# Attention scores of a vision block from the 32 rows of one key head, two heads at a time

## The chip, the cores and the metric

One core of one Trainium2 chip runs the whole program. The metric is the device time of one execution in microseconds. The kernel before took 289.92 us (median of 3 runs, 289.75 to 291.29).

## The reference

Sixteen images are cut into 36 patches each, embedded to 256 values, and get a class token in front: 592 tokens. Then comes one transformer block: layer norm, attention with 16 query heads that share 4 key and value heads (16 values each, q and k normalised and rotated by position), a projection and a residual; then layer norm and a mixture of 8 experts (two chosen for each token) beside one shared expert. The part around the change, cut to what matters:

```python
k = jnp.repeat(k, n_rep, axis=1)            # each of 4 key heads serves 4 query heads
scores = jnp.einsum('bhqd,bhkd->bhqk', q, k) * scale
scores = jnp.where(mask[None, None], scores, -jnp.inf)
attn = jax.nn.softmax(scores, axis=-1)
y = jnp.einsum('bhqk,bhkd->bhqd', attn, v)
```

## The kernel before

Tokens are taken in 6 groups of 3 images (T = 111 tokens). Numbers are split into a high and a low part (fp32r each), and products are made of three matmuls (high x high, high x low, low x high), so that fp32's precision is kept at one pass per matmul.

For each group, PE transposes q and k (step `heads_t`, line 915), and ACT copies them to `qT` and `kT` (step `heads_copy`, line 540). Both have 128 partitions: 32 rows for each of the 4 key heads j, the 16 high and the 16 low parts of q one under the other. `qT` has 4 x 111 = 444 columns, the four query heads that share a key head. `kT` has two halves: the high part of k twice (for q's high and low), and the low part twice.

A score step n = 4 g + j (24 of them) makes the 111 x 444 scores of group g and key head j in one PSUM bank, of which there are SCORES = 3, taken in turn. Before the change it multiplies all 128 rows of `qT` by `k_own`, a copy of `kT` in which only the 32 rows of head j are not zero. `k_own` has two buffers, cleared once by GpSimd (line 387), and is filled by four DVE copies of 32 rows for each group (step `spread_k`, line 743). A third matmul with the identity adds the mask. The code is at lines 917 to 931, its matmuls are in `product`, line 818.

ACT takes exp of the bank (line 545) into one of DEEP = 4 buffers, and a value step n (line 942) multiplies it by 32 columns of v (16 values, a one for the sum, zeros). That product is in plain fp32, two matmuls in the profile, and lands on PSUM partitions 32 j to 32 j + 31. So exp n waits for score n and value n - 4, a score n for exp n - 3 (its bank), and value n for exp n. Then come `o_copy` (ACT), `out_t` (PE, line 952), `attend` (DVE), `attn_t`, `attn_high`, `attn_low`, `project`, the residual, the second layer norm, `ffn_t` (line 999), and the router's `logits`.

The order of the work on each engine is not written out by hand: `schedule()` gives each step a time (group g's steps at 4 g + t slots of 1.2 us, scores, exps and values at n + t, from the tables `PAIR` and `ATTENTION`), sorts them all, and each engine walks this one list and issues its own steps in that order. Every engine's queue is in order, so a step that waits holds all steps behind it on its engine. On PE the list runs in this part: score 0, 1, 2, heads_t 4, score 3, 4, value 0, score 5, value 1, score 6, value 2, score 7, heads_t 5, value 3, score 8, and so on, score n + 5 behind value n, with out_t, attn_t, project, ffn_t and logits of the groups in between. After the attention the experts' products follow (lines 818 and 837) in a loop to the end.

Of the kernel before, what the change touches and what calls it, by code (L numbers as in the profile page):

```python
# [9 lines left out]
F32R = mybir.dt.float32r  # L10
# [4 lines left out]
P = 128  # L15
# [9 lines left out]
T = PER_GROUP * SEQ  # L25
GROUPS = -(-BATCH // PER_GROUP)
PADDED = GROUPS * T
HEADS, KV, D = 16, 4, 16
REP = HEADS // KV
QKV = HID + 2 * KV * D  # L30
WIDE = 2 * D
# [16 lines left out]
SCORES = 3  # L48
# [4 lines left out]
def later(i, v, n):  # L53
# [16 lines left out]
PAIR = {  # L70
    "score": -2.16, "exp": -0.35, "value": 2.76}
ATTENTION = {
    "spread_k": -5.24, "split_w": 4.00, "o_copy": 5.96, "out_t": 7.12, "attend": 7.41, "attn_t": 10.35,
    "attn_high": 10.82, "attn_low": 10.96, "project": 12.33, "residual": 13.65, "ln2_root": 14.84,
    "ln2_apply": 15.73, "ffn_t": 19.39, "ffn_high": 20.04, "ffn_low": 20.91, "logits": 22.14,
    "read_logits": 22.26, "compare": 22.62, "rank": 23.10}
# [36 lines left out]
def vit_block(nc, x, clsrows, w_tok, w_qkv, w_proj, w_gate, beta, w_exp, w_sh, rope, mask, ident,  # L113
              before, c_dram, out):
    with ExitStack() as ctx:
        def sb(name, shape, dt=F32):
            return ctx.enter_context(nc.sbuf_tensor(name, shape, dt))

        def sem(name):
            return ctx.enter_context(nc.semaphore(name))  # L120
# [18 lines left out]
        mask_r = sb("mask_r", [T, REP, T], F32R)  # L139
        id_r = sb("id_r", [T, T], F32R)  # L140
# [34 lines left out]
        heads = sb("heads", [T, HEADS + 2 * KV, WIDE])  # L175
        v_one = sb("v_one", [T, GROUPS, KV, WIDE])
        kT = [sb(f"kT{g}", [P, 2, T], F32R) for g in range(GROUPS)]
        k_own = [sb(f"k_own{i}", [P, KV, 2, T], F32R) for i in range(2)]

        attn_ffn = [sb(f"attn_ffn{i}", [P, REP * T]) for i in range(DEEP)]  # L180
        probs = [t[0:T].rearrange("p (r t) -> p r t", r=REP) for t in attn_ffn]
# [31 lines left out]
        qT = [w_lo[1][:, g * REP * T:(g + 1) * REP * T] for g in range(GROUPS)]  # L213
# [23 lines left out]
        ps_score = [banks[i][0:T, 0:REP * T] for i in range(SCORES)]  # L237
# [54 lines left out]
        heads_l = sem("heads_l")  # L292
        heads_ps = sem("heads_ps")
        zeroed = sem("zeroed")
        k_ready = sem("k_ready")
        qT_ready = sem("qT_ready")
        kT_ready = sem("kT_ready")
        score_ps = sem("score_ps")
        exp_ready = sem("exp_ready")
# [76 lines left out]
        @block.gpsimd  # L376
        def _(pool):
            steps = [0]

            def settle(ins):  # L380

                steps[0] += 1
                ins.then_inc(pool_step, 1)
                pool.wait_ge(pool_step, steps[0])

            for i in range(2):
                pool.memset(k_own[i][:].bitcast(mybir.dt.uint32), 0).then_inc(zeroed, 1)
            pool.memset(minus_half[:], -0.5).then_inc(zeroed, 1)
            pool.wait_ge(zeroed, 3)

            pool.dma_start(before_sb[:], before).then_inc(d_late, 16)
            pool.dma_start(beta_sb[:], beta.partition_broadcast(T)).then_inc(d_late, 16)
            for step, g in ORDER:
                if step == "x_low":
                    pool.wait_ge(xs_hi, g + 1)
                    if g >= XBUF:
                        pool.wait_ge(embedded, g - XBUF + 1)
                    nc.gpsimd.tensor_tensor(x_lo[g % XBUF], xraw[:, g], x_hi[g % XBUF].bitcast(F32),
                                            ALU.subtract).then_inc(xs_lo, 1)
                elif step == "turn":  # L400
                    if g == 0:
                        pool.wait_ge(d_rope, 16)
                    pool.wait_ge(qkn_ready, g + 1)
                    if g >= 2:
                        pool.wait_ge(heads_l, g - 1)
                    nc.gpsimd.tensor_tensor(rot[g % 2][:], qkn[:], cos_sb[:, None, :].broadcast_to([T, HEADS + KV, D]),
                                            ALU.mult)
                    nc.gpsimd.tensor_tensor(
                        turned[g % 2][:, :, 0:D // 2], qkn[:, :, D // 2:D],
                        sin_sb[:, None, 0:D // 2].broadcast_to([T, HEADS + KV, D // 2]), ALU.mult)  # L410
                    nc.gpsimd.tensor_tensor(
                        turned[g % 2][:, :, D // 2:D], qkn[:, :, 0:D // 2],
                        sin_sb[:, None, D // 2:D].broadcast_to([T, HEADS + KV, D // 2]),
                        ALU.mult).then_inc(turned_ready, 1)
                elif step == "ln2_root":

                    pool.wait_ge(ln2_stats, g + 1)
                    nc.gpsimd.tensor_scalar(deviation[:, 1, g:g + 1], moments[:, 1, g, 1:2], LN_EPS, None,
                                            ALU.add).then_inc(variance_eps, 1)
                    pool.wait_ge(variance_eps, g + 1)  # L420
                    nc.gpsimd.tensor_tensor(rstd[:, 1, g:g + 1], deviation[:, 1, g:g + 1], minus_half[:],
                                            ALU.pow).then_inc(ln2_root, 1)
                elif step == "rank":

                    if g == 0:
                        pool.wait_ge(d_late, 32)
                    pool.wait_ge(compared, g + 1)
                    settle(nc.gpsimd.tensor_tensor(equal[:], equal[:], before_sb[:], ALU.mult))
                    settle(nc.gpsimd.tensor_tensor(greater[:], greater[:], equal[:], ALU.add))
                    settle(nc.gpsimd.tensor_tensor(greater[:, :, 0:4], greater[:, :, 0:4], greater[:, :, 4:8], ALU.add))  # L430
                    settle(nc.gpsimd.tensor_tensor(greater[:, :, 0:2], greater[:, :, 0:2], greater[:, :, 2:4], ALU.add))
                    nc.gpsimd.tensor_tensor(rank[:, g], greater[:, :, 0], greater[:, :, 1], ALU.add).then_inc(ranked, 1)
                elif step == "route":

                    pool.wait_ge(ranked, GROUPS)
                    settle(nc.gpsimd.tensor_scalar(chosen[:], rank[:], TOP - 0.5, None, ALU.is_lt))
                    pool.wait_ge(tanh_ready, 1)
                    settle(nc.gpsimd.tensor_scalar(sigm[:], half_tanh[:], 0.5, 0.5, ALU.mult, ALU.add))
                    nc.gpsimd.tensor_tensor(coef[:], chosen[:], sigm[:], ALU.mult).then_inc(coef_ready, 1)
# [155 lines left out]
        def _(dve):  # L595
# [75 lines left out]
            for step, g in ORDER:  # L671
# [53 lines left out]
                elif step == "heads_low":  # L725
# [4 lines left out]
                    h4 = heads[:, HEADS:HEADS + KV].rearrange("p j (two d) -> p j two d", two=2)  # L730
                    nc.vector.tensor_tensor(k4, rot[g % 2][:, HEADS:HEADS + KV, None, :].broadcast_to([T, KV, 2, D]),  # L731
                                            h4, ALU.subtract).then_inc(heads_l, 1)
                elif step == "spread_k":


                    dve.wait_ge(kT_ready, g + 1)
                    if g == 0:
                        dve.wait_ge(zeroed, 2)
                    if g >= 2:
                        dve.wait_ge(score_ps, KV * (g - 1))  # L740
                    for j in range(KV):
                        rows = slice(WIDE * j, WIDE * (j + 1))
                        last = nc.vector.tensor_copy(k_own[g % 2][rows, j], kT[g][rows])  # L743
                    last.then_inc(k_ready, 1)
                elif step == "attend":
                    dve.wait_ge(out_ps, g + 1)
                    o4 = ps_out.rearrange("p (h w) -> p h w", w=WIDE)
# [66 lines left out]
        def _(pe):  # L814
            def product(dst, pairs):

                for i, (left, right) in enumerate(pairs):
                    last = nc.tensor.matmul(dst, left, right, start=(i == 0), stop=(i == len(pairs) - 1))  # L818
                return last
# [51 lines left out]
            for step, g in ORDER:  # L871
                if step == "embed_a":
# [5 lines left out]
                    for n, (left, right) in enumerate(embed_pairs(g)[:3 * KF // 2]):  # L878
                        nc.tensor.matmul(ps_embed[g % 2], left, right, start=(n == 0), stop=False,  # L879
                                         skip_group_check=True)  # L880
                elif step == "embed_b":
# [3 lines left out]
                    for n, (left, right) in enumerate(rest):  # L885
                        last = nc.tensor.matmul(ps_embed[g % 2], left, right, start=False,  # L886
                                                stop=(n == len(rest) - 1), skip_group_check=True)
                    last.then_inc(embedded, 1)
                elif step == "norm_t":
# [3 lines left out]
                    for k in range(KH):  # L893
                        last = nc.tensor.transpose(ps_xnT[:, k * T:(k + 1) * T], xn[:, k * P:(k + 1) * P],
                                                   id_sb[0:T, 0:T])
# [10 lines left out]
                elif step == "heads_t":  # L906
# [5 lines left out]
                    for b in range(REP + 2):  # L912
                        dst = ps_qT if b < REP else ps_kT
                        at = (b % REP) * T
                        last = nc.tensor.transpose(dst[:, at:at + T], blocks[:, b], id_sb[0:T, 0:T])  # L915
                    last.then_inc(heads_ps, 1)
                elif step == "score":
                    if g == 0:
                        pe.wait_ge(mask_ready, 1)
                        pe.wait_ge(h_ready, GROUPS)  # L920
# [1 line left out]
                        pe.wait_ge(xnT_l, GROUPS)  # L922
                    if g % KV == 0:
                        pe.wait_ge(qT_ready, g // KV + 1)
                        pe.wait_ge(k_ready, g // KV + 1)
                    if g >= SCORES:
                        pe.wait_ge(exp_ready, g - SCORES + 1)
                    k_, q_ = k_own[g // KV % 2], qT[g // KV]
                    product(ps_score[g % SCORES],
                            [(k_[:, g % KV, half], q_) for half in range(2)] +  # L930
                            [(id_r[:], mask_r[:].rearrange("p r t -> p (r t)"))]).then_inc(score_ps, 1)
                elif step == "value":
                    group, j = g // KV, g % KV
                    if g == 0:
# [3 lines left out]
                    if j == 0 and group >= 2:  # L938
# [5 lines left out]
                                     stop=True).then_inc(value_ps, 1)  # L944
                elif step == "out_t":
# [5 lines left out]
                    for r in range(REP):  # L951
                        last = nc.tensor.transpose(ps_out[:, r * P:(r + 1) * P], oT[:, r * T:(r + 1) * T], id_sb[:])  # L952
# [140 lines left out]
```

## Time and profile before

| | |
|---|---|
| median of 3 runs | 289.92 us |
| span of the profiled execution, first to last instruction (the page gives no other time of it) | 288.5 us |
| mean granted TensorE clock | 0.984 |
| PE matmuls busy | 266.0 us, 92% |
| DVE busy | 186.7 us, 65% |
| ACT busy | 139.0 us, 48% |
| GpSimd busy | 39.9 us, 14% |
| DMA, mean over the span | 73 GB/s |

PE is TensorE's matmul, PEld its weight load, which can run beside matmuls, DVE VectorE, ACT ScalarE, POOL GpSimd. The span covers the profiled instructions, the time of a run also what lies around them. Busy times of PE count overlapping matmuls once; a matmul's printed duration includes its way through the array, so that the distance between two starts tells what one costs in a row of them. The chain of waits follows the last instruction back to the start, at each step to what released it.

### The profile page before, as it was taken

How to read it: one execution, taken by the hardware profiler on the slowest of the kernel's cores; microseconds unless marked ns; L12 is line 12 of the kernel's file. 1: busy time of each engine (PE TensorE's matmuls, PEld its weight loads, DVE VectorE, ACT ScalarE, POOL GpSimd, SP SyncE). 2: the span in 40 equal slices, each digit the busy share in tenths (PEclk: the TensorE clock that was granted, in tenths of full speed). 3: DMA queues.
4: the chain of work that ended last, by engine and by line, in shares of the span. 5: the costliest groups of instructions: out<-in, count | busy, mean ns of one | idle time of the engine just before them, and what ended most of it. 6: DMA issues, size and time to landing. Idle time of an engine off the chain costs nothing.

```text
span 288.5 us, 5132 instructions
## 1 busy us (share of the span) xinstructions
PE 266.0 (92%) x1762; PEld 237.5 (82%) x1762; DVE 186.7 (65%) x444; ACT 139.0 (48%) x314; POOL 39.9 (14%) x78
## 2 busy tenths in 40 slices
PE   0878848999999999999999999999999999999994
PEld 0768736444554898999999999999999999999993
DVE  2389996334445756458767777677587677776552
ACT  5364646543444436345445445455354454454342
POOL 6195352001002563000000000000000000000000
PEclk9999995999999999999999999999999999999998
DMA  7990000000001400960140320500501400000002
GB/s 246 318 385 12 1 1 0 2 0 0 0 2 25 195 2 3 307 250 2 26 193 3 116 105 1 210 9 0 218 0 27 191 0 0 0 0 2 0 0 84
DMA packets 4294, 21.18 MB, mean 73 GB/s; under 512 B 815, under 2 KB 1582, under 8 KB 2998
## 3 DMA queue, kind: packets, MB, share of 16 engines
q1 hardware_dynamic: 4214, 20.95, 20.1%
q8 instruction: 9, 0.15, 0.2%
q0 software_dynamic: 64, 0.03, 0.1%
q14 instruction: 7, 0.06, 0.1%
HBM read 20.35 MB, written 0.63 MB: 73 GB/s over the span
## 4 chain that ended last, share of the span: by engine, by line
PE 83%; DVE 10%; DMA 2%; issue 2%; POOL 1%; ACT 1%; SPq 1%; POOLq 0%; DVEq 0%; ACTq 0%
PE bank L818 49%; PE bank L837 20%; PE bank L942 7%; DMA id_sb<-ident_in 2%; PE bank L879 2%; PE bank L886 1%; DVE heads L727 1%; DVE k_own L743 1%; PE bank L983 1%; DVE xn L619 1%; PE bank L915 1%; DVE heads L731 1%; PE bank L952 1%; DVE small_lo L679 1%; DVE stats L688 0%
## 5 line engine op out<-in xcount | busy, mean ns | idle before, releaser
L818 PE MATMUL bank<-x_hi,w_hi 128*128 128x296 f32 x288 | 87.0, 302 | 0.1
L818 PE MATMUL bank<-x_hi,w_lo 128*128 128x296 f32 x288 | 86.5, 301 | 0.0
L818 PE MATMUL bank<-x_lo,w_hi 128*128 128x296 f32 x288 | 86.3, 300 | 0.0
L463 ACT ACTIVATE attn_ffn<-bank 128x296 f32<-128x296 f32 x72 | 30.1, 418 | 65.0 <-PE bank L818 65.0
L818 PEld LDWEIGHTS bank<-x_hi,w_hi 128*128 128x128 f32 x288 | 54.4, 189 | 0.4 <-DVE biased L781 0.4
L818 PEld LDWEIGHTS bank<-x_lo,w_hi 128*128 128x128 f32 x288 | 54.6, 190 | 0.0
L818 PEld LDWEIGHTS bank<-x_hi,w_lo 128*128 128x128 f32 x288 | 54.5, 189 | 0.0
L645 DVE TENSOR_TENSOR attn_ffn<-bank,early_late 128x296 f32<-128x296 f32 x64 | 29.8, 466 | 24.7 <-PE bank L818 24.7
L444 ACT ACTIVATE split_hi<-mid 128x296 fp32r<-128x296 f32 x72 | 32.3, 450 | 24.6 <-DVE mid L650 19.0
L837 PE MATMUL bank<-split_hi,w_hi 128*128 128x296 f32 x144 | 43.3, 301 | 0.5 <-DVE split_lo L659 0.5
L837 PE MATMUL bank<-split_hi,w_lo 128*128 128x296 f32 x144 | 43.1, 299 | 0.0
L837 PE MATMUL bank<-split_lo,w_hi 128*128 128x296 f32 x144 | 43.1, 299 | 0.0
L659 DVE TENSOR_TENSOR split_lo<-mid,split_hi 128x296 fp32r<-128x296 f32 x72 | 33.4, 464 | 14.2 <-ACT split_hi L444 14.2
L625 DVE TENSOR_TENSOR w_lo<-wraw,w_hi 128x512 fp32r<-128x512 f32 x54 | 37.2, 690 | 5.1 <-ACT w_hi L444 4.8
L444 ACT ACTIVATE w_hi<-wraw 128x512 fp32r<-128x512 f32 x54 | 33.6, 624 | 3.3 <-PE bank L837 3.3
L650 DVE TENSOR_TENSOR mid<-attn_ffn 128x296 f32<-128x296 f32 x64 | 29.9, 468 | 6.7 <-DVE attn_ffn L645 1.0
L837 PEld LDWEIGHTS bank<-split_hi,w_hi 128*128 128x128 f32 x144 | 27.2, 189 | 0.7 <-DVE split_lo L659 0.7
L837 PEld LDWEIGHTS bank<-split_lo,w_hi 128*128 128x128 f32 x144 | 27.4, 190 | 0.0
L837 PEld LDWEIGHTS bank<-split_hi,w_lo 128*128 128x128 f32 x144 | 27.1, 188 | 0.0
L942 PE MATMUL bank<-attn_ffn,v_one 111*32 111x444 f32 x48 | 21.5, 548 | 0.0
L818 PEld LDWEIGHTS bank<-w_lo,k_own 128*111 128x111 f32 x48 | 7.6, 193 | 15.2 <-issue 11.3
L545 ACT ACTIVATE attn_ffn<-bank 111x444 f32<-111x444 f32 x24 | 12.7, 540 | 15.3 <-PE bank L942 15.3
(135 smaller groups left out, 323.8 us busy)
## 6 DMA issues: line engine op xcount, KB each, us to landing
wraw<-w_exp_in SPq DMA_DIRECT2D x8, 1536.0 KB, 6.5
early_late<-coef_scratch SPq DMA_DIRECT2D x1, 2072.0 KB, 9.9
early_late<-x_in SPq DMA_DIRECT2D x6, 333.0 KB, 6.4
wraw<-w_sh_in SPq DMA_DIRECT2D x1, 1536.0 KB, 9.6
small_raw<-w_tok_in SPq DMA_DIRECT2D x2, 384.0 KB, 4.2
out_dram<-small_raw SPq DMA_DIRECT2D x2, 296.0 KB, 2.6
small_raw<-w_qkv_in SPq DMA_DIRECT2D x1, 384.0 KB, 6.4
early_late<-coef_scratch SPq DMA_DIRECT2D x1, 296.0 KB, 4.8
```

Source lines behind the costliest of these rows:

```text
L444: return nc.scalar.activation(dst, src, ACT.Copy)
L463: nc.scalar.activation(silu[v % 2], ps_gate[v % 2], ACT.Silu).then_inc(silu_ready, 1)
L545: nc.scalar.activation(probs[g % DEEP].rearrange("p r t -> p (r t)"), ps_score[g % SCORES], ACT.Exp, scale=SCALE).then_inc(exp_ready, 1)
L619: nc.vector.tensor_scalar(dst, h_all[:, g], moments[:, which, g, 0:1], rstd[:, which, g:g + 1], ALU.subtract, ALU.mult).then_inc(ready, 1)
L625: nc.vector.tensor_tensor(w_lo[b][:, at], wraw[b][:, at], w_hi[b][:, at].bitcast(F32), ALU.subtract).then_inc(we_lo, 1)
L645: nc.vector.tensor_tensor(upc[v % 2], ps_up[v % 2], cbc[:, e, c * HALF:(c + 1) * HALF], ALU.mult).then_inc(up_read, 1)
L650: nc.vector.tensor_tensor(mid[v % 2][:], upc[v % 2], silu[v % 2], ALU.mult).then_inc(mid_ready, 1)
L659: nc.vector.tensor_tensor(mid_lo[v % HBUF], mid[v % 2][:], mid_hi[v % HBUF].bitcast(F32), ALU.subtract).then_inc(mid_l, 1)
L818: last = nc.tensor.matmul(dst, left, right, start=(i == 0), stop=(i == len(pairs) - 1))
L837: last = nc.tensor.matmul(ps_y[c][hid], down(w[b], m, hid), h[v % HBUF], start=False, stop=False, skip_group_check=True)
L879: nc.tensor.matmul(ps_embed[g % 2], left, right, start=(n == 0), stop=False, skip_group_check=True)
L942: nc.tensor.matmul(ps_value[group % 2][WIDE * j:WIDE * (j + 1), :], v_one[:, group, j], probs[g % DEEP].rearrange("p r t -> p (r t)"), sta ...
```

## The change

The copy `k_own`, its clearing, its step `spread_k` and its semaphore are taken out. A score step multiplies only the 32 rows of its head in `kT` and `qT`. Scores are issued for two n at a time, at the place of the even one: the first half of `kT` for n and n + 1, the second half for both, then the two masks. Both heads' matmuls are in different rows of the array and go to different banks. A pair waits for the bank of its second score, so for exp n - 2, where score n waited for exp n - 3. Odd n issue nothing.

```diff
 ATTENTION = {
-    "spread_k": -5.24, "split_w": 4.00, "o_copy": 5.96, "out_t": 7.12, "attend": 7.41, "attn_t": 10.35,
+    "split_w": 4.00, "o_copy": 5.96, "out_t": 7.12, "attend": 7.41, "attn_t": 10.35,
-        k_own = [sb(f"k_own{i}", [P, KV, 2, T], F32R) for i in range(2)]
...
-            for i in range(2):
-                pool.memset(k_own[i][:].bitcast(mybir.dt.uint32), 0).then_inc(zeroed, 1)
             pool.memset(minus_half[:], -0.5).then_inc(zeroed, 1)
-            pool.wait_ge(zeroed, 3)
+            pool.wait_ge(zeroed, 1)
...
-                elif step == "spread_k":
-                    dve.wait_ge(kT_ready, g + 1)
-                    if g == 0:
-                        dve.wait_ge(zeroed, 2)
-                    if g >= 2:
-                        dve.wait_ge(score_ps, KV * (g - 1))
-                    for j in range(KV):
-                        rows = slice(WIDE * j, WIDE * (j + 1))
-                        last = nc.vector.tensor_copy(k_own[g % 2][rows, j], kT[g][rows])
-                    last.then_inc(k_ready, 1)
...
-                elif step == "score":
+                elif step == "score" and g % 2 == 0:
...
                     if g % KV == 0:
                         pe.wait_ge(qT_ready, g // KV + 1)
-                        pe.wait_ge(k_ready, g // KV + 1)
-                    if g >= SCORES:
-                        pe.wait_ge(exp_ready, g - SCORES + 1)
-                    k_, q_ = k_own[g // KV % 2], qT[g // KV]
-                    product(ps_score[g % SCORES],
-                            [(k_[:, g % KV, half], q_) for half in range(2)] +
-                            [(id_r[:], mask_r[:].rearrange("p r t -> p (r t)"))]).then_inc(score_ps, 1)
+                        pe.wait_ge(kT_ready, g // KV + 1)
+                    if g + 1 >= SCORES:
+                        pe.wait_ge(exp_ready, g + 1 - SCORES + 1)
+                    for half in range(2):
+                        for n in (g, g + 1):
+                            rows = slice(WIDE * (n % KV), WIDE * (n % KV + 1))
+                            nc.tensor.matmul(ps_score[n % SCORES], kT[n // KV][rows, half], qT[n // KV][rows],
+                                             start=(half == 0), stop=False, skip_group_check=True)
+                    for n in (g, g + 1):
+                        nc.tensor.matmul(ps_score[n % SCORES], id_r[:], mask_r[:].rearrange("p r t -> p (r t)"),
+                                         start=False, stop=True, skip_group_check=True).then_inc(score_ps, 1)
```

## Rows read from the trace of the kernel before

**Rows 1.** Stretches: length; PE, PEld, DVE, ACT, POOL busy; clock, DMA share, GB/s.

```profile
40.00:45.00 5.00, 2.60 (x13) 2.12 (x14) 4.88 (x14) 2.82 (x9) 2.64 (x4) 0.88 0.00 0
...
50.00:55.00 5.00, 5.00 (x16) 1.58 (x15) 2.16 (x7) 2.34 (x6) 0.00 (x0) 0.93 0.01 3
55.00:60.00 5.00, 5.00 (x24) 2.74 (x25) 1.07 (x4) 3.36 (x7) 0.00 (x0) 1.00 0.00 0
...
120.00:288.00 168.00, 164.54 (x1195) 164.06 (x1193) 116.03 (x242) 81.23 (x179) 0.00 (x0) 0.99 0.18 68
```

**Rows 2.** Chain of waits by time: start us, us, what.

```profile
50.77 0.86 PE bank L942 x2
51.63 0.78 PE bank L818 x3
```

**Rows 3.** Timeline of PE, one score and value: start us, us, then the instruction.

```profile
51.56 0.45 PE L818 MATMUL bank<-w_lo,k_own 128*111 128x444 f32 x1
...
51.85 0.36 PE L818 MATMUL bank<-w_lo,k_own 128*111 128x444 f32 x1
52.05 0.36 PE L818 MATMUL bank<-mask_r,id_r 111*111 111x444 f32 x1
...
52.34 0.93 PE L942 MATMUL bank<-attn_ffn,v_one 111*32 111x444 f32 x2
```

**Rows 4.** Timeline of PE, values 22 and 23 and what follows.

```profile
92.50 0.57 PE L942 MATMUL bank<-attn_ffn,v_one 111*32 111x444 f32 x2
...
92.90 0.54 PE L942 MATMUL bank<-attn_ffn,v_one 111*32 111x444 f32 x2
...
93.37 0.26 PE L818 MATMUL bank<-small_hi,x_hi 128*111 128x8 f32 x1
```

**Rows 5.** Timeline of ACT, the exp behind value 1 at 52.34.

```profile
53.37 0.54 ACT L545 ACTIVATE attn_ffn<-bank 111x444 f32<-111x444 f32 x1 [0.58 <-PE bank L942]
```

**Rows 6.** Timeline of PE at the attention's start, 41 to 49 us.

```profile
41.44 0.79 PE L915 MATMUL bank<-id_sb,heads 111*128 111x111 f32 x6 [1.54 <-DVE heads L731]
43.19 0.63 PE L818 MATMUL bank<-w_lo,k_own 128*111 128x444 f32 x2 [0.96 <-DVE k_own L743]
...
43.87 0.94 PE L818 MATMUL bank<-w_lo,k_own 128*111 128x444 f32 x2
...
44.98 0.94 PE L818 MATMUL bank<-w_lo,k_own 128*111 128x444 f32 x2
...
47.17 1.37 PE L915 MATMUL bank<-id_sb,heads 111*128 111x111 f32 x6 [0.88 <-DVE heads L731]
```

**Rows 7.** Timeline of DVE in the same stretch.

```profile
41.71 1.33 DVE L743 CAST k_own<-kT 32x222 fp32r<-32x222 f32 x4
...
44.28 2.18 DVE L743 CAST k_own<-kT 32x222 fp32r<-32x222 f32 x4
...
46.83 0.28 DVE L731 TENSOR_TENSOR heads<-rot,heads 111x128 f32<-111x128 f32 x1
```

**Rows 8.** Instructions on tile k_own: ns min/median/max, first and last start.

```profile
L743 DVE CAST k_own<-kT x24: 254/268/886, 41.7 to 72.2; 32x222 fp32r<-32x222 f32 x24
L387 POOL MEMSET k_own<- x2: 837/837/837, 0.7 to 1.5; 128x888 uint32 x2
```

**Rows 9.** Timeline of ACT, 42 to 50 us.

```profile
42.94 0.23 ACT L444 ACTIVATE v_one<-bank 111x64 f32<-111x64 f32 x1
43.68 0.62 ACT L444 ACTIVATE heads<-rot 111x256 fp32r<-111x256 f32 x2 [0.51 <-DVE rot L724]
44.31 1.28 ACT L545 ACT_TABLE_LOAD   x1
45.61 0.97 ACT L545 ACTIVATE attn_ffn<-bank 111x444 f32<-111x444 f32 x2
...
49.26 0.98 ACT L545 ACTIVATE attn_ffn<-bank 111x444 f32<-111x444 f32 x2
```

**Rows 10.** Chain of waits at the program's start.

```profile
2.55 6.00 DMA id_sb<-ident_in
```

More of the change, by code:

```diff
@@ L294, in vit_block @@
         zeroed = sem("zeroed")
-        k_ready = sem("k_ready")
         qT_ready = sem("qT_ready")
```

## The prediction, made before the changed kernel was run

> **What bounds the kernel now.** I read the busy time by stretch first. From 50 us TensorE (PE) is busy without a gap, at a granted clock of 1.00 (2.4 GHz) from 55 us, and in the experts' stretch 120 to 288 us it is busy for 164.5 of 168 us; there nothing of the change runs, so that stretch only moves as a whole. Two earlier stretches are different: at 40 to 45 us PE is busy for half the time and VectorE (DVE) for 4.88 of 5 us, and the clock falls to 1.2 GHz at about 43.8 us (0.88 in that stretch) and comes back at about 50.7 us (0.93 in 50 to 55) [rows 1]. The chain of waits for the attention then has PE alone in it, in alternation: a value step (0.86 us, line 942) and a score step (0.78 us, line 818, three matmuls) [rows 2]. So a score costs what PE spends on it, and in front of about 50 us what DVE, ScalarE (ACT) and the order of PE's queue allow.
>
> Inside one score: its first key matmul starts at 51.56, the second at 51.85, the mask's at 52.05, the next value's at 52.34 [rows 3]. A matmul of 444 columns that follows another in the same layout costs 0.20 us; where the layout changes (value's 32 columns to the full array and back) it costs 0.09 us more: 0.29 + 0.20 + 0.29 = 0.78.
>
> **The change part by part.**
>
> *The pair of scores.* Before, two scores are 2 x 0.78 = 1.56 us and two values 1.72. After, a pair has four key matmuls of 32 rows and two masks. No row shows two row tiles at once. The nearest is line 942: values 22 and 23 alone stand next to each other in PE's order, write different 32 columns of the array, and their four passes start as 92.50 (two), 92.90 (two), with the next work at 93.37: 0.87 us for both, as much as one [rows 2, 4]. I take the same for rows: the two heads' matmuls of one half start together. Then the pair is 0.29 (first half, layout changed) + 0.20 (second half) + 0.09 (change to the full array) + 0.20 (first mask) + 0.29 (second mask, layout changed) = 1.07, a gain of 0.49. Low end of its price: without the middle change, 0.98. High end, all four alone and each with its load exposed: 4 x 0.29 + 0.09 + 0.20 + 0.29 = 1.74, a loss of 0.18. I take 1.07 because the column tiles of rows 4 behave so.
>
> The Trainium skill ("TensorE: Matmul & The Clock Gate", Part 3) has a rule against this: a weight load overlaps matmuls in flight only where their row group differs, and here each second half's load goes to rows that are still streaming. This trace disagrees for the full array: the second key's and the mask's load go to busy rows, and the mask starts 0.20 us after the key [rows 3]. By the page the pair would cost about 0.09 more and the sum below would be about 0.8 us smaller; I go by the row.
>
> *The values.* With `score` emitted only for even n, PE's order from score 6 on is value, value, pair. Before, each value from 0 to 18 had a score behind it. Sorting the planner's times gives ten value pairs that change: (0,1), (6,7), (10,11), (14,15), (18,19) become adjacent as (22,23) is now; (2,3), (4,5), (8,9), (12,13), (16,17) keep a transpose (heads_t, out_t, ffn_t) between them. An adjacent pair takes 0.87 instead of 1.72. But it has a price: a pair m, m+1 now waits for exp m-2, which waits for value m-6, the first of the two values just ahead. exp starts 0.17 us after PE's next slot could begin (52.34 + 0.86 = 53.20 against 53.37), takes 0.54 [rows 5], and PE starts some 0.06 later (DVE's end 47.11 to PE's 47.17 [rows 6, 7]): 0.77 us of stall. Where the values are apart, the second value's 0.86 hides it. ACT has one exp and at most one 0.5 to 0.6 us copy in such a gap, so it is not late for another reason.
> So with pairs numbered by their first score: 8, 10, 14, 18, 22 (values apart) gain 0.49 each, 2.45. Pairs 12, 16, 20 (values adjacent) cost 0.87 + 0.77 + 1.07 = 2.71 against 3.28, gain 0.57 each, 1.71. Values 18, 19 have no score behind them: gain 0.86. Together 5.0 us. All other steps of PE there are as before, and after value 19 the queue is the same on every engine, so the rest is moved as a whole, the experts' weights too (their loads are released by steps that move along).
>
> *The start, up to scores 6 and 7.* `spread_k` goes: 24 copies on DVE, median 268 ns and up to 886 [rows 8]. Two sets of it, at 41.71 and 44.28 (2.18 us), stand ahead of heads_low of group 4, and score 0 waited until 43.19 for the first [rows 6, 7]. Without them scores 0 and 1 follow the transposes of 41.44 at about 42.2 and end at 43.2. ACT cannot start heads_high 4 before its copy of v ends (42.94 + 0.23 = 43.17), ends it at 43.8, loads the exp table for 1.28, and exp 0 is done at 45.64 against 46.15 before [rows 9]. Here a new wait bites: scores 2, 3 need exp 0 (score 2 needed none), and the transposes of group 4 (47.17 before) are queued behind them, though heads_low 4 is ready some 2 us sooner. Behind those wait ACT's qT and kT copies, then exp 2, then scores 4, 5.
> At 1.2 GHz: a pair is about 4 x 0.37 + 0.1 = 1.6 (one score is 43.87 to 44.98 = 1.11, a third of it 0.37), the transposes 1.37 [rows 6]. Scores 2, 3: 45.7 to 47.3; transposes to 48.7; exp 2 starts 0.72 after them as before (49.26 less 48.54 [rows 6, 9]) and ends at 49.9; scores 4, 5 from 50.0. If the clock is back at 50.7, they end at 51.3, values 0, 1 at 52.2, scores 6, 7 at 54.0. Before, the same work is done at 55.65, or 54.8 without value 2, which lies in between: a gain of 0.8. If the clock stays low some 3.5 us longer, as PE now idles from 43.2 to 45.7 and again for 1.3 us: a loss of 0.3. If it stays high until after the transposes: a gain of 1.4 to 2.2. I take 0.8.
>
> *Rest.* GpSimd's two clears of k_own (0.84 us each) end 1.7 us earlier work at the start; its next two small DMAs go out that much sooner, while PE's first matmul waits for id_sb (issued 2.55, landed 8.55) [rows 8, 10]. I take 0, with 0.3 either way for their meeting that load. DVE's four later sets lie in idle time of DVE beside a full PE: nothing.
>
> **Sum.** 5.0 + 0.8 = 5.8 us. Against the profiled execution's span of 288.5 that is 282.7; its page gives no time of its own outside the span, and the median of the three runs is 1.4 above it. 289.92 - 5.8 = 284.1.
>
> **Rivals.**
> A. *The row tiles take turns.* Nothing here shows rows, only columns. Each key matmul still costs 0.20: a pair is 0.29 + 3 x 0.20 + 0.09 + 0.20 + 0.29 = 1.47. Then 5 x 0.09 + 3 x 0.17 + 0.86 = 1.8, the start 0.2: 287.9. For it: they are another type and share the moving operand's path. Against: rows 4.
> B. *They take turns with loads exposed* (1.74): 5 x -0.18 + 3 x -0.10 + 0.86 = -0.3, the start about -0.2: 290.4, no change to be told.
> C. *The clock* (the slower side). Place: PE's idle times at 43 to 50 us, the 0.77 us stalls after, and key matmuls that now fill 32 rows. If the clock of 1.2 GHz outlasts 50.7 us, each further microsecond at it costs 0.5. From some 12 us longer (to about 62 us) the gain is gone; at 20 us longer it is 5.8 - 10 = 4 slower, 294. Against: value's 32 columns run at clock 1.00 for the whole of 55 to 60 us [rows 1], in which PE is never idle.
> D. *The exps decide everywhere.* If ACT's copies get between value m-6 and exp m-2, the stall is 1.3 instead of 0.77 and meets the split pairs partly too: about 3 us less of gain, 287.
>
> **From this to numbers.** Forecast (rows together, start between -0.3 and +2.2, pair 0.98 to 1.16) 0.70, own range 282.0 to 286.2; A 0.13; B 0.05; C 0.05; D 0.07. Range for 8 in 10: 282.4 to 287.9. Half a per cent (1.45 us) is about what can be told from no change here: faster has the forecast, A, D: 0.88 after taking 0.02 from their edges; within it B and those edges: 0.08; slower 0.04.
>
> **What would show it.** Key matmuls of two heads with the same start, a pair of 1.05 to 1.15 us in PE's order; values 6 and 7 done in 0.87 us, followed by an idle PE of about 0.8 us that ends with attn_ffn of line 545; no k_own; exp 0 about 0.5 us sooner but group 4's transposes after 47.3. Starts 0.20 us apart within a half mean A. A clock row below 1.00 beyond 55 us means C. The prediction is wrong if the experts' first full stretch begins less than 3 or more than 8 us sooner.

## The result, and the profile after

The changed kernel takes 291.76 us (median of 20 runs), the kernel before 289.84 us (median of 20 runs beside them). The ratio is 1.0055, with a 95% interval of 1.0031 to 1.0079: slower by half a per cent, where 284.1 and faster was forecast. The ratios in this document leave out a kernel's longest runs where they stand apart at a lower mean clock (for the changed kernel 4 of 20, all near 299 us, at 0.931 to 0.937; none of the kernel before); the medians are of all runs.

The profiled execution took 291.01 us, with a span of 289.1 us, 0.6 more than before. Its busy time by stretch against [rows 1] (columns as there):

```profile
40.00:45.00 5.00, 2.96 (x17) 1.59 (x15) 3.90 (x11) 3.32 (x13) 2.19 (x4) 0.90 0.00 0
...
50.00:55.00 5.00, 3.71 (x10) 1.11 (x10) 0.63 (x2) 1.98 (x7) 0.00 (x0) 0.50 0.00 0
55.00:60.00 5.00, 4.41 (x12) 1.85 (x13) 0.69 (x1) 2.02 (x4) 0.00 (x0) 0.50 0.00 0
60.00:65.00 5.00, 5.00 (x20) 1.74 (x18) 0.58 (x2) 2.82 (x6) 0.00 (x0) 0.90 0.01 3
...
120.00:288.00 168.00, 165.16 (x1203) 164.68 (x1201) 116.55 (x243) 81.83 (x180) 0.00 (x0) 1.00 0.19 70
```

The experts' stretch is as before (PE busy 165.16 us against 164.54). What is new stands at 50 to 60 us: the granted clock is 0.50, 1.2 GHz. It fell at 43.95 us, as before (43.8), but came back only at 61.0 and not at 50.7: 17.1 us at 1.2 GHz against 6.8. Both times are worked out from the clock of half-microsecond stretches.

TensorE's timeline, the start of the attention, against [rows 6] and [rows 3]:

```profile
42.36 0.79 PE L899 MATMUL bank<-id_sb,heads 111*128 111x111 f32 x6 [1.55 <-DVE heads L727]
43.09 0.65 PE L916 MATMUL bank<-w_lo,kT 32*111 32x444 f32 x4
43.66 0.85 PE L919 MATMUL bank<-mask_r,id_r 111*111 111x444 f32 x2
46.59 1.08 PE L916 MATMUL bank<-w_lo,kT 32*111 32x444 f32 x4 [2.07 <-ACT attn_ffn L541]
47.60 1.08 PE L919 MATMUL bank<-mask_r,id_r 111*111 111x444 f32 x2
48.48 1.31 PE L899 MATMUL bank<-id_sb,heads 111*128 111x111 f32 x6
51.19 1.08 PE L916 MATMUL bank<-w_lo,kT 32*111 32x444 f32 x4 [1.40 <-ACT attn_ffn L541]
52.20 1.08 PE L919 MATMUL bank<-mask_r,id_r 111*111 111x444 f32 x2
53.21 1.70 PE L931 MATMUL bank<-attn_ffn,v_one 111*32 111x444 f32 x4
55.59 1.08 PE L916 MATMUL bank<-w_lo,kT 32*111 32x444 f32 x4 [0.68 <-ACT attn_ffn L541]
56.60 1.08 PE L919 MATMUL bank<-mask_r,id_r 111*111 111x444 f32 x2
57.61 1.69 PE L931 MATMUL bank<-attn_ffn,v_one 111*32 111x444 f32 x2
```

Line 916 is a pair's four key matmuls, line 919 its two masks, line 931 the values. The reader sees the two things that the prediction named: the transposes of group 4 (48.48) behind scores 2, 3, and three waits for an exp (2.07, 1.40 and 0.68 us). And one that it took too lightly: key and mask matmuls of a pair still take 2.02 us (51.19 to 53.21) when the clock was to be back.

Later, at 2.4 GHz, against [rows 3, 4]:

```profile
66.32 0.94 PE L931 MATMUL bank<-attn_ffn,v_one 111*32 111x444 f32 x4
68.03 0.65 PE L916 MATMUL bank<-w_lo,kT 32*111 32x444 f32 x4 [0.78 <-ACT attn_ffn L541]
68.61 0.66 PE L919 MATMUL bank<-mask_r,id_r 111*111 111x444 f32 x2
69.10 0.35 PE L949 MATMUL bank<-id_sb,attn 111*128 111x111 f32 x2
```

Values 6 and 7 (four matmuls in one row) start at 66.32, and PE waits 0.78 us for an exp before the next pair starts at 68.03, as forecast (0.77). In the timeline of the narrow stretch 67.9 to 68.05 the first row of this pair counts its matmuls:

```profile
68.03 0.45 PE L916 MATMUL bank<-w_lo,kT 32*111 32x444 f32 x2 [0.78 <-ACT attn_ffn L541]
```

x2: two key matmuls are in the array at 68.03 to 68.05, so the row tiles do run together. The four need 0.58 us (68.03 to 68.61), and a pair in front of a value 1.18 (61.62, 62.21, 62.80 are its three starts), not 1.07. A lone 32-row score's two key matmuls take 0.57 us (in a run below): two heads' four cost no more than one head's two.

Where the 0.6 us of span come from, by the same steps in both profiles:

| | before | after | change |
|---|---|---|---|
| transposes of group 3 start | 41.44 | 42.36 | +0.9 |
| scores to 9 and values to 3 done | 58.6 (59.42 less value 4, 0.86) | 62.80 | +3.3 more |
| value 22 starts | 92.50 | 93.63 | -3.1 |
| last instruction | 288.5 | 289.1 | -0.5 (not placed) |

### The profile page after: what moved, and what is told of

Same layout as the page of the kernel before. It is cut to its first block, busy times and chain, and to the rows that moved or that the text cites. A ratio compares the mean times of both kernels' runs of the same rounds, so it can differ in the third digit from the quotient of the medians.

```text
span 289.1 us, 5102 instructions
## 1 busy us (share of the span) xinstructions
PE 260.8 (90%) x1762; PEld 231.8 (80%) x1762; DVE 180.0 (62%) x420; ACT 138.2 (48%) x314; POOL 38.4 (13%) x76
## 4 chain that ended last, share of the span: by engine, by line
PE 80%; DVE 8%; ACT 3%; SPq 2%; issue 2%; DMA 2%; POOL 1%; POOLq 0%; DVEq 0%; ACTq 0%
PE bank L802 43%; PE bank L821 20%; PE bank L931 6%; PE bank L916 3%; PE bank L919 3%; DMA small_raw<-w_gate_in 2%; PE bank L899 1%; DVE heads L723 1%; PE bank L972 1%; ACT attn_ffn L541 1%; PE bank L941 1%; DVE xn L615 1%; DVE heads L727 1%; PE bank L870 1%; PE bank L863 1%
## 5 line engine op out<-in xcount | busy, mean ns | idle before, releaser
L931 PE MATMUL bank<-attn_ffn,v_one 111*32 111x444 f32 x48 | 18.6, 603 | 0.0
L916 PEld LDWEIGHTS bank<-w_lo,kT 32*111 32x111 f32 x48 | 3.9, 197 | 15.1 <-issue 8.0
```

The lines of the kernel that those rows point to most:

```text
L916: nc.tensor.matmul(ps_score[n % SCORES], kT[n // KV][rows, half], qT[n // KV][rows], start=(half == 0), stop=False, skip_group_check=True)
L931: nc.tensor.matmul(ps_value[group % 2][WIDE * j:WIDE * (j + 1), :], v_one[:, group, j], probs[g % DEEP].rearrange("p r t -> p (r t)"), sta ...
```

## The experiments

Two theories stood against each other. W: the pair's wait for exp 0, 2 and 4 leaves PE idle at 44 to 56 us, and idle times hold the clock down. R: it is the 32-row matmuls that don't bring the clock back. I began with W.

**Clears put back.** The first matmul of the profile came 0.86 us late.

```diff
+            for i in range(2):
+                pool.memset(spare[i][:].bitcast(mybir.dt.uint32), 0).then_inc(zeroed, 1)
```

> The changed kernel with GpSimd's two clears of 888 columns put back (on a spare tile), nothing else. In the profile of the changed kernel PE's first matmul came 0.86 us later (9.45 against 8.59), as id_sb landed later, and GpSimd's two small DMAs went out 1.4 us sooner. Theory S: those earlier DMAs delay the loads on SP's queue; then the first matmul is back at about 8.6 us and the time about 0.9 us below the changed kernel's (290.9 where that is 291.8). Rival: the loads' landing differs from run to run by itself; then the first matmul lies anywhere between 8.5 and 9.5 and the median is the changed kernel's within 0.3 us.

Measured: 291.73 us (12 runs; ratio 1.0034, 0.9998 to 1.0069), the changed kernel's time; but the kernel before ran at 291.18 beside it, 1.3 more than in the result. By the ratios it would be 0.6 us faster (1.0034 against 1.0055), which the intervals don't tell from nothing. The first matmul came at 8.62 in its profile. Over all profiles, it came at 8.59, 8.62, 9.44, 8.71 and 8.44 where GpSimd's DMAs went out at 2.71, and at 9.45, 9.20, 9.07, 9.11, 9.80, 8.96 and 8.84 where they went out at 1.30. That leans to theory S by some 0.4 us, but the ranges overlap. Nor does an early first matmul carry through: in this profile the transposes of group 3 start at 43.59, later than the changed kernel's 42.36. Left open, and small.

**Lone scores.** The order and waits of before, but 32 rows and no k_own.

```diff
-                elif step == "score" and g % 2 == 0:
+                elif step == "score":
...
+                    rows = slice(WIDE * (g % KV), WIDE * (g % KV + 1))
+                    for half in range(2):
+                        nc.tensor.matmul(ps_score[g % SCORES], kT[g // KV][rows, half], qT[g // KV][rows], ...)
```

> The 32-row scores without k_own, but issued one by one in the old order (score n waits for exp n-3 as before). Theory W (the pair's new wait for exp 0, 2 and 4 leaves PE idle at 44 to 56 us, and that holds the clock at 1.2 GHz for 17.1 us instead of 6.8): here scores 0 to 2 follow each other, the clock is low no longer than in the kernel before (up to about 7 us). A lone score then costs 0.29 + 0.20 to 0.29 + 0.29 + 0.09 = 0.87 to 0.96 us against 0.78, 24 times: 2 to 4 us more, less 1 us at the start: 291 to 293. Rival R (matmuls of 32 rows themselves don't bring the clock up): low clock beyond 55 us here too, and 294 or more.

Measured: 318.6 us (6 runs, 310.6 to 319.9), 27 us slower than the kernel before beside it (291.18). W had said 291 to 293 and falls. Its busy time by stretch:

```profile
50.00:100.00 50.00, 50.00 (x98) 17.84 (x96) 6.47 (x17) 12.33 (x26) 0.81 (x2) 0.50 0.00 0
100.00:110.00 10.00, 10.00 (x28) 4.21 (x27) 2.24 (x6) 3.03 (x7) 0.79 (x2) 0.72 0.01 2
```

PE is busy for 50.00 of 50 us and the clock is 1.2 GHz in all of them. It had fallen at 44.1 us and came back only at 105.5, within score 19, with PE busy all the time between. So 32-row scores don't keep the clock down for ever: it came back with four of them still to come. The Trainium skill ("TensorE: Matmul & The Clock Gate", "Why this matters for your kernels") advises to keep TensorE busy without gaps to get the full clock. By that rule this stretch had to be at 2.4 GHz; the trace disagrees, with no idle time in it.

**Pairs with full rows.** The changed order and its wait, with k_own and 128 rows.

```diff
-                            nc.tensor.matmul(ps_score[n % SCORES], kT[n // KV][rows, half], qT[n // KV][rows],
+                            nc.tensor.matmul(ps_score[n % SCORES], k_own[n // KV % 2][:, n % KV, half], qT[n // KV],
```

> The kernel before with its k_own and all 128 rows, but scores issued in pairs in the changed kernel's order and with its wait for exp n-2. It tells the order from the row tiles. Theory W: idle PE and low clock as in the changed kernel (until 58 to 61 us or later), a pair costs 0.29 + 4 x 0.20 + 0.29 = 1.38 us against the changed kernel's measured 1.18, and DVE's copies stay: 293 to 295. Rival R: the full rows bring the clock back at about 51 us as before, and the time is 288 to 290.

Measured: 292.25 us over all 12 runs, but they fall into two groups, 288.7 to 290.6 and 293.9 to 295.8; the ratio, from the lower six, is 0.9962 (0.9925 to 1.0000). The profile is of the lower group. Its TensorE timeline:

```profile
47.03 1.79 PE L931 MATMUL bank<-w_lo,k_own 128*111 128x444 f32 x4 [0.58 <-ACT attn_ffn L545]
...
52.01 1.03 PE L931 MATMUL bank<-w_lo,k_own 128*111 128x444 f32 x4 [1.40 <-ACT attn_ffn L545]
52.88 0.57 PE L934 MATMUL bank<-mask_r,id_r 111*111 111x444 f32 x2
53.38 0.94 PE L946 MATMUL bank<-attn_ffn,v_one 111*32 111x444 f32 x4
55.00 1.06 PE L931 MATMUL bank<-w_lo,k_own 128*111 128x444 f32 x4 [0.68 <-ACT attn_ffn L545]
```

And its busy time by stretch, with the granted clock behind the five engines:

```profile
45.00:50.00 5.00, 4.42 (x14) 3.20 (x14) 3.50 (x10) 2.28 (x4) 1.89 (x3) 0.50 0.00 0
50.00:55.00 5.00, 2.92 (x15) 1.44 (x13) 1.38 (x5) 2.75 (x8) 0.00 (x0) 0.96 0.00 0
```

The clock is back at 50.4 us, as R says, though PE waits for an exp here too: 1.40 and 0.68 us as in the changed kernel, but 0.58 in front of scores 2, 3 where that has 2.07. A pair costs 0.87 + 0.50 = 1.37. What sets the upper group apart no profile shows; its mean clock is lower (0.956 to 0.967 against 0.973 to 0.994), and its times are those that W gave. So this run speaks for R, but doesn't rule W out by itself.

**Four banks.** A pair waits for exp n-3 only, scores 2 and 3 for none. Two more waits, not shown, guard the fourth bank.

```diff
+        score_bank = [0 if n == GROUPS * KV - 1 else n % 4 for n in range(GROUPS * KV)]
+        ps_score = [banks[i][0:T, 0:REP * T] for i in score_bank]
...
-                    if g + 1 >= SCORES:
-                        pe.wait_ge(exp_ready, g + 1 - SCORES + 1)
+                    if g >= 4:
+                        pe.wait_ge(exp_ready, g - 2 if g + 2 < GROUPS * KV else g - 1)
```

> The changed kernel with a fourth PSUM bank in the scores' turn (bank 3, free until the router's first transpose), so that a pair waits for exp n-3 and scores 2, 3 for none. Theory W: the idle times in front of scores 2, 4 and 6 go or shrink, the clock is back by about 51 to 54 us, and the four later stalls of 0.78 us go too (3.1 us): 4 to 7 us below the changed kernel, 285 to 288. Rival R: the stalls go (3 us) but the clock stays low until about 61 us: 288.5 to 289.5.

Measured: 284.1 to 295.0 us in 14 runs, median 291.65. The mean clock goes with the time: 0.976 at 284.11, 0.927 at 294.98. The ratio from the five fastest is 0.9809 (0.9761 to 0.9856). The profile is one of the long ones (293.43), here its busy time by stretch:

```profile
45.00:75.00 30.00, 30.00 (x79) 10.77 (x78) 5.29 (x12) 12.36 (x27) 1.39 (x3) 0.50 0.00 1
75.00:80.00 5.00, 5.00 (x21) 2.82 (x22) 1.03 (x3) 1.24 (x3) 0.81 (x2) 0.67 0.00 0
```

No idle time, and 34.1 us at 1.2 GHz (44.2 to 78.3). In this run taking the waits away did not bring the clock back: W falls again. R's own numbers (low until about 61 us, 288.5 to 289.5) weren't met either. By their mean clocks (0.958 to 0.976, against 0.939 here) the five fastest had it back sooner; none of them has a profile.

**Extra full matmuls in the idle times.** They write a free bank, and nothing reads it.

```diff
+            FILL = {('qkv', 5): 6, ('score', 0): 8, ('heads_t', 4): 6, ('value', 1): 3}
...
+                for _ in range(FILL.get((step, g), 0)):
+                    nc.tensor.matmul(banks[7][0:T, 0:REP * T], id_r[:], mask_r[:].rearrange("p r t -> p (r t)"),
+                                     start=True, stop=True)
```

> The changed kernel with extra matmuls into a free bank (the mask's: 111 rows, 444 columns, full array), only where PE would idle at the attention's start: 6 behind the last qkv, 8 behind scores 0, 1, 6 behind group 4's transposes, 3 behind values 0, 1. What the runs so far say: with lone 32-row scores PE was never idle from 42 to 104 us and the clock still stayed at 1.2 GHz, with 128-row pairs it was back at about 50 us in spite of idle times. Theory R (the 32-row matmuls are what holds the clock low): these 23 full matmuls keep it at 2.4 GHz or bring it back by 50 us; 17 us at 1.2 GHz go, 5 to 7 us less than the changed kernel's 291.8: 285 to 287. Theory W (idle times): the same, since idle times are filled too; the next kernel but one tells them apart.

**The same in the kernel before.**

```diff
+            FILL = {('qkv', 5): 6, ('heads_t', 3): 3, ('score', 2): 3}
```

> The kernel before with the same extra matmuls in its own idle times (6 behind the last qkv, 3 behind group 3's transposes, 3 behind score 2). Its low clock lasts 6.8 us; if that goes, about 2 us less (in part it covers waits for DVE): 287 to 289. Against the filled changed kernel it tells what the change is worth with the clock taken out: by the starts in the profiles 2 to 3 us.

**Extra matmuls of 32 rows.** As the first of these, but:

```diff
-                    nc.tensor.matmul(banks[7][0:T, 0:REP * T], id_r[:], mask_r[:].rearrange("p r t -> p (r t)"),
+                    nc.tensor.matmul(banks[7][0:T, 0:REP * T], kT[0][0:WIDE, 0], qT[0][0:WIDE],
```

> As the filled changed kernel, the same 23 extra matmuls of 444 columns at the same places, but with 32 rows (head 0 of group 0) in place of 111. Theory R: the clock falls at about 44 us and stays low to 61 us or longer, and the extra matmuls cost twice the time: 291 to 298. Theory W: as with full ones, 285 to 287.

Measured, the ratios against the runs of the kernel before on the same chip (290.57):

| | median | ratio | 95% interval |
|---|---|---|---|
| changed, 23 full extra matmuls | 286.27 | 0.9844 | 0.9806 to 0.9882 |
| before, 12 full extra matmuls | 289.98 | 0.9984 | 0.9954 to 1.0013 |
| changed, 23 extra matmuls of 32 rows | 292.66 | 1.0068 | 1.0028 to 1.0109 |

The busy time by stretch of the changed kernel with full extra matmuls:

```profile
40.00:45.00 5.00, 5.00 (x26) 4.06 (x25) 3.37 (x8) 2.79 (x11) 2.02 (x3) 0.78 0.00 0
...
50.00:65.00 15.00, 14.04 (x64) 5.51 (x63) 2.69 (x7) 8.17 (x19) 0.00 (x0) 1.00 0.00 1
```

And of the kernel with 32-row ones:

```profile
50.00:60.00 10.00, 10.00 (x29) 4.71 (x27) 1.32 (x3) 3.64 (x9) 0.00 (x0) 0.50 0.01 2
```

With full ones the clock was at 1.2 GHz for 3.4 us (38.8 to 42.2), and at 1.00 in the stretch from 50 to 65, in spite of the waits for an exp that are still there. With 32-row ones at the same places it was low as long at first (38.6 to 42.0), but fell again at 48.9 and stayed low for 13.7 us with PE busy throughout. This is the pair of runs that tells R from W: both fill the same idle times (the waits for an exp that are left in front of 52 us are 0.64 and 0.19 us with full ones, 0.48 with 32-row ones). The two kinds differ in their operands too (identity and mask against k and q); no run separates that from the rows.

The kernel before with full extra matmuls was expected at 287 to 289 and isn't faster, though its clock is low for 3.4 us (39.1 to 42.5) instead of 6.8. Against it the changed kernel with full ones gives the nearest price of the change with the clock kept up: 286.27 against 289.98, 3.7 us faster, with other numbers of extra matmuls in the two.

**Four banks and full extra matmuls.**

```diff
+            FILL = {('qkv', 5): 6, ('score', 2): 4, ('heads_t', 4): 2}
```

> The four banks and full extra matmuls together (6 behind the last qkv, 4 behind scores 2, 3, 2 behind group 4's transposes). The four banks alone ran between 284.1 and 295.0 us, with a profile that was at 1.2 GHz from 44 to 77 us though PE was never idle. Theory R: with the clock kept up it is at the lower edge of these in all runs: 282 to 285. Theory W has nothing to mend here (no idle times): about as the four banks alone, median 291.

Measured: 279.54 us, 278.8 to 281.4 in 6 runs, ratio 0.962 (0.9578 to 0.9661): better than both kernels, and 2.5 us below the 282 that was expected at best. The wide spread of the four banks alone (10.9 us) is down to 2.5. TensorE's timeline from 43 to 85 us has no wait left in it, also where two values are adjacent:

```profile
59.20 0.94 PE L942 MATMUL bank<-attn_ffn,v_one 111*32 111x444 f32 x4
60.07 0.66 PE L927 MATMUL bank<-w_lo,kT 32*111 32x444 f32 x4
60.66 0.66 PE L930 MATMUL bank<-mask_r,id_r 111*111 111x444 f32 x2
61.16 0.35 PE L960 MATMUL bank<-id_sb,attn 111*128 111x111 f32 x2
```

**Lone scores with full extra matmuls at the start.** Does the clock need them all along, or only once?

```diff
+            FILL = {('qkv', 5): 6, ('score', 2): 6, ('heads_t', 4): 4}
```

> The lone 32-row scores (318.6 us, clock 1.2 GHz from 44 to 105 us) with full extra matmuls at the start: 6 behind the last qkv, 6 behind score 2, 4 behind group 4's transposes. After the start its PE does exactly the same as without them. Theory R says only that lone 32-row scores and 32-column values don't bring the clock up. R1, they don't hold it either: it falls again within some us of the last extra matmul, 305 to 318. R2, once up it stays up (as in the filled changed kernel): low for under 7 us, a lone score costs 0.95 us or so against 0.78, 24 x 0.17 = 4 us more than the kernel before, less 1 to 2 us of clock: 291 to 294. By theory W (idle times) the extra matmuls change nothing of the later part, as PE was not idle there: 315 or more.

Measured: 294.93 us (ratio 1.0141, 1.009 to 1.0192), 24 us less than without them, though everything behind 51 us is the same work. From 50 us on the clock is 1.00 (busy time by stretch):

```profile
45.00:50.00 5.00, 5.00 (x19) 3.80 (x19) 1.91 (x4) 2.50 (x5) 2.00 (x3) 0.66 0.00 0
50.00:55.00 5.00, 5.00 (x17) 1.88 (x15) 0.93 (x3) 3.15 (x8) 0.00 (x0) 1.00 0.02 3
...
75.00:80.00 5.00, 5.00 (x19) 1.97 (x18) 0.99 (x4) 2.38 (x5) 0.35 (x1) 1.00 0.00 0
```

TensorE's timeline there:

```profile
53.44 0.65 PE L923 MATMUL bank<-w_lo,kT 32*111 32x444 f32 x2
54.01 0.45 PE L925 MATMUL bank<-mask_r,id_r 111*111 111x444 f32 x1
54.40 0.93 PE L937 MATMUL bank<-attn_ffn,v_one 111*32 111x444 f32 x2
```

So R2 in the main: from 49.9 us on, work that stayed at 1.2 GHz to 105.5 us without the extra matmuls holds 2.4 GHz. But not always: in this same profile the clock had come up at 43.1 and fell again at 46.5, behind the lone scores 0, 1 and 2 (43.57 to 46.37) and with no idle time (PE busy 5.00 of 5 us from 45 to 50). It came back at 49.9, behind six full extra matmuls and the transposes of group 4, as four more had begun. A lone score of 32 rows costs 0.96 us (53.44 to 54.40) against 0.78, and the time is a little above the 291 to 294 of R2.

**Full rows in the best kernel.** `k_own`, its clears and its copies are back too; shown is the matmul alone.

```diff
-                            nc.tensor.matmul(ps_score[n], kT[n // KV][rows, half], qT[n // KV][rows],
+                            nc.tensor.matmul(ps_score[n], k_own[n // KV % 2][:, n % KV, half], qT[n // KV],
```

> The best kernel so far (four banks, full extra matmuls, 279.5 us) with k_own and all 128 rows back, all else the same. The clock is kept up in both, so it prices the row tiles alone: a pair measured 1.18 us with them and 0.88 + 0.50 = 1.38 without, 12 x 0.20 = 2.4 us, and DVE's copies at the start another 0.5 to 1.5: 282.5 to 284. If row tiles were worth nothing by themselves: 280.

Measured: 283.78 us (ratio 0.9779, 0.9743 to 0.9814), 4.2 us more than with row tiles: inside the expected 282.5 to 284, but more than the 2.9 to 3.9 that this was added up from. Seven pairs and what lies between them, from the pair at 50.90 to the one at 71.33 in the kernel with row tiles and from 50.36 to 72.30 in this one, take 20.43 and 21.94 us: 0.22 a pair, 2.6 for the twelve. The rest isn't placed: the two profiles start their value 22 at 84.00 and 85.43, but the former is of one of the two long runs of its kernel (281.26, mean clock 0.986; the four near 279.3 have 0.997 or 0.998).

## Why the prediction was wrong

Point by point, by its own steps.

*The pair.* Mechanism right, size off: 1.18 us, not 1.07. The term that was too small is the second half of the keys: 0.29, not 0.20 (the four key matmuls take 0.58 or 0.59, forecast 0.49), though the layout doesn't change in front of it. The two masks take 0.59, forecast 0.58. Seven pairs from 10 to 22: 0.8 us less gain. The rule of the Trainium skill ("TensorE: Matmul & The Clock Gate", Part 3) on loads into busy row groups, weighed there and set aside, would have put the pair at 1.16: for the row tiles it came closer than the row of the full array.

*The values.* Right: adjacent ones take the time of one, and the stall is 0.78 us where 0.77 was forecast. Overlooked: an out_t between two values changes the layout on both sides and costs 0.62 us (63.66 to 64.28 in the changed kernel). Before, it stood between a mask and a value and took 0.53 (59.42 to 59.95), of which 0.09 was spared in the mask's step: 0.44. Four times 0.18 is 0.7 us. From score 10 on 4.5 us were forecast; less 0.8 and 0.7 makes 3.0, and 3.1 were measured.

*The start.* This is the step that failed: the clock's return. The prediction had a gain of 0.8, with -0.3 as the worst, and 0.5 for scores 8, 9; measured is 3.3 us of loss, beside 0.9 us that were there before the attention began. Its waits were where the prediction put them (2.07, 1.40 and 0.68 us, against 2.5, 1.3 and 0.77). But it had the clock back at 50.7, or "some 3.5 us longer", and the stretch at 1.2 GHz was 10.3 us longer. What the runs show in its place: with 32-row scores the clock comes back late, at 61.0 us here and at 105.5 with lone scores, though PE has no idle time there. The full extra matmuls undo this: 5.5 us in the medians (286.27 against 291.76; by the ratios to the kernel before 6.1), and value 22 starts at 88.65 instead of 93.63.

Two smaller terms of the start were off as well. A pair at 1.2 GHz was put at 1.6 us and took 1.89 in front of the transposes (46.59 to 48.48) and 2.02 in front of values. And by the prediction's own half a us for each, 3.5 us more at 1.2 GHz would have made the worst case 0.8 - 1.75 = -0.95, not -0.3.

*Rival C* is what came, at a chance of 0.05. Its price was near: 10.3 us at half a us each make 5.2, and the start came out 4.6 below the forecast (3.3 + 1.3). Its point of decision was too far (12 us), as the gain was smaller than I had it: with the clock kept up, 3.7 us and not 5.8. What I held against it was a wrong reading of [rows 1]: the clock of 1.00 at 55 to 60 us, with values of 32 columns, stands behind 128-row scores that ran while it came back. The row shows that the clock is held through such values there, as the lone scores with extra matmuls show from 49.9 us on; it doesn't show that it would have come back without those scores.

Rivals A and B are out by the two key matmuls at 68.03 and the 0.58 us for four; D is out by the stall of 0.78.

Open: the 0.9 us ahead of the attention. What decides when the clock comes back with 32-row scores: it was 61.0 us in the changed kernel, 63.1 with the clears put back, 62.5 with 32-row extra matmuls, 78.3 with four banks, 105.5 with lone scores. That may be behind the changed kernel's four runs near 299 us too, which have no profile; with full extra matmuls none of its 6 runs is like them. What sets apart the two groups of runs of the pairs with full rows. And what idle times cost by themselves: the upper of these groups may be such a case.

## What to carry to other kernels

A change that leaves the work of an array engine the same in time but gives it fewer rows or columns can cost more by the clock than it saves: look where the clock is low before the change, and ask whether what follows still brings it back. A granted clock of 1.00 in a stretch shows that the clock was held there, not that this work would have raised it. And when steps are paired, list what becomes adjacent and whose buffer both need: here one more bank and twelve throwaway matmuls turned a loss of 0.5% into a gain of 3.8%.

## What the runs showed of the hardware

- Matmuls of 32 rows (fp32r, 444 columns, at 2.4 GHz) in different row groups and banks run at the same time: four of them take 0.58 us, two in one row group 0.57, four with 128 rows 0.87.
- In the attention of this kernel with lone 32-row scores the clock was 1.2 GHz for 61 us (44.1 to 105.5) with PE busy all the time, full masks, transposes and projections among its work. With 16 full matmuls at the start the same work was at 2.4 GHz from 49.9 us on, though the first three lone scores had just been followed by a fall, at 46.5.
- 23 extra matmuls of 111 rows at the attention's start left the clock at 2.4 GHz from 42.2 us on; 23 of 32 rows at the same places let it fall at 48.9 for 13.7 us.
- A change of layout costs about 0.09 us each time here (0.29 against 0.20 us between starts), and so does the second key matmul into the same 32 rows, without a change of layout; what the 0.09 is made of the runs don't show. The four transposes of out_t cost 0.62 us between two values, 0.44 between a mask and a value.
